# Two pairs of slot buffers, one form of scatter for all groups, and the late queries' sums on VectorE

**Profiler page.** How to read it: one execution, slowest core, us unless ns; L and a number is a source line. 1 busy time by engine, 2 the same in 40 slices (tenths; PEclk the granted TensorE clock), 3 DMA queues, 4 the chain that set the end, 5 groups by cost and what they waited for, 6 DMA issues and landing times.

```text
span 1491.5 us, 22320 instructions
## 1 busy us (share of the span) xinstructions
PE 1435.8 (96%) x7508; PEld 1212.7 (81%) x7509; DVE 653.9 (44%) x1451; ACT 615.9 (41%) x1036; POOL 383.5 (26%) x374
## 2 busy tenths in 40 slices
PE   6999999989988889999999999999999999999997
PEld 5768787777876778888989888899889888898886
DVE  7535666567887562211633521155323331253111
ACT  5534554266876553222523521255423422253222
POOL 4202232236765522102113111022202112021111
PEclk9999999999998989999999999999999999999999
DMA  9410221229648675112523512156514422052112
GB/s 205 62 60 29 85 94 48 85 77 170 184 110 214 140 207 120 15 28 27 156 85 82 141 58 42 13 156 170 133 28 105 98 71 42 7 139 65 20 36 28
DMA packets 82214, 135.63 MB, mean 91 GB/s; under 512 B 32594, under 2 KB 32722, under 8 KB 81140
## 3 DMA queue, kind: packets, MB, share of 16 engines
q1 hardware_dynamic: 64532, 97.67, 24.3%
q0 software_dynamic: 17632, 37.30, 13.3%
HBM read 94.42 MB, written 40.53 MB: 90 GB/s over the span
## 4 chain that ended last, share of the span: by engine, by line
PE 85%; DVE 4%; DMA 3%; POOL 3%; issue 2%; ACT 2%; another core or an unknown queue 1%; SPq 0%; POOLq 0%; DVEq 0%; ACTq 0%
PE pg L1065 16%; PE pg L1067 16%; PE pg L1066 16%; PE pj L1065 9%; PE pj L1067 9%; PE pj L1066 9%; PE pt L1472 2%; POOL slot_table L644 2%; PE pj L1304 1%; PE pg L1270 1%; PE pg L1332 1%; PE pt L1086 1%; DMA out_rows<-ost,etab 1%; DMA slot_table<-pack,dest 1%
## 5 line engine op out<-in xcount | busy, mean ns | idle before, releaser
L1065 PE MATMUL pg<-xe_hi,w_hi 128*128 128x512 f32 (+2 forms) x1152 | 402.7, 350 | 8.9 <-DVE xe_lo L1548 8.9
L1066 PE MATMUL pg<-xe_lo,w_hi 128*128 128x512 f32 (+2 forms) x1152 | 401.9, 349 | 0.0
L1067 PE MATMUL pg<-xe_hi,w_lo 128*128 128x512 f32 (+2 forms) x1152 | 401.8, 349 | 0.0
L2022 DVE TENSOR_TENSOR hp<-gl,pg 128x512 f32<-128x512 f32 x136 | 93.5, 688 | 574.2 <-ACT gl L1036 562.7
L746 POOL DMA_INDIRECT out_rows<-ost,etab x62 | 98.2, 1584 | 725.3 <-ACT ost L1020 357.6
L1065 PEld LDWEIGHTS pg<-xe_hi,w_hi 128*128 128x128 f32 x1152 | 219.5, 191 | 34.7 <-issue 8.1
L1066 PEld LDWEIGHTS pg<-xe_lo,w_hi 128*128 128x128 f32 x1152 | 219.5, 191 | 25.1
L1067 PEld LDWEIGHTS pg<-xe_hi,w_lo 128*128 128x128 f32 x1152 | 219.4, 190 | 25.0
L1036 ACT ACTIVATE gl<-pg 128x512 f32<-128x512 f32 x136 | 81.4, 598 | 367.6 <-PE pg L1067 363.9
L1065 PE MATMUL pj<-w_hi,hg_hi 128*128 128x512 f32 x448 | 177.6, 397 | 0.0
L1066 PE MATMUL pj<-w_lo,hg_hi 128*128 128x512 f32 x448 | 174.8, 390 | 0.0
(11 more groups left out here) (269 smaller groups left out, 2048.4 us busy)
## 6 DMA issues: line engine op xcount, KB each, us to landing
stage<-w SPq DMA_DIRECT2D x96, 512.0 KB
xr<-x SPq DMA_DIRECT2D x8, 1024.0 KB, 9.1
out_rows<-xr SPq DMA_DIRECT2D x8, 1024.0 KB
x_rows<-xn SPq DMA_DIRECT2D x8, 1024.0 KB
x_in<-x SPq DMA_DIRECT2D x7, 1024.0 KB, 5.3
x_rows<-zrow POOLq DMA_DIRECT2D x1, 2304.0 KB
late_xT<-xT_hi SPq DMA_DIRECT2D x2, 1024.0 KB, 3.9
late_xT<-xT_lo SPq DMA_DIRECT2D x2, 1024.0 KB, 6.0
```

The lines of the kernel that those rows point to most:

```text
L1065: nc.tensor.matmul(o, lh, rh, start=start, stop=False)
L1066: nc.tensor.matmul(o, lh, rl, start=False, stop=False)
L1067: return nc.tensor.matmul(o, ll, rh, start=False, stop=stop)
L2022: v.tensor_tensor(hp[j % 2][:], gl[j % 2][:], pg[:, 2 + j % 2, :], ALU.mult).then_inc(s_hp, 1)
```

**Starting point.**

| | us |
|---|---|
| median of 3 runs (1490.76 to 1492.77) | 1492.74 |
| the profiled execution, its own time | 1493.58 |
| its span in the profile | 1491.5 |
| TensorE matmuls busy | 1435.8 (96%) |
| VectorE busy | 653.9 (44%) |
| ScalarE busy | 615.9 (41%) |
| GpSimd busy | 383.5 (26%) |

**Computes.**

```python
def _layernorm(x, axis=-1, eps=1e-05): ...
# x (2, 2048, 512) f32; ctx (2, 77, 512); 8 heads of 64; 8 experts, top 2, CAP = 1280 rows each
def attn(x):                     # linear attention, feature map elu + 1
    Q, K, v = fm(x @ Wq + bq), fm(x @ Wk + bk), x @ Wv + bv
    KV = einsum('nshd,nshv->nhdv', K, v / L)
    Z = 1.0 / (einsum('nlhd,nhd->nlh', Q, K.sum(axis=1)) + 1e-6)
    return einsum('nlhd,nhdv,nlh->nlhv', Q, KV, Z) * L
def xattn(q_in, ctx, mask):      # one small head, scores normalised, head tiled 16 times
    s = (q_in @ Wq + bq) @ (ctx @ Wk + bk).T / sqrt(512)
    s = (s - mean(s)) / (std(s, ddof=1) + 1e-8) + where(mask, -1e-32, 0)
    return tile(softmax(s) @ (ctx @ Wv + bv), 16) @ Wout + bout
def ffn(h):                      # routed experts
    top_v, top_i = top_k(h @ Wg.T, 2); gates = softmax(top_v)
    pos = position of each (token, choice) within its expert, in order; keep = pos < CAP
    batch[e, pos] = h[token]     # rows sorted by expert
    a, b = split(batch @ W1); y = (gelu(a) * b) @ W2
    out[token] += gate * keep * y[expert, pos]
x = x + attn(layernorm(x)); x = x + xattn(layernorm(x), ctx, mask); return x + ffn(layernorm(x))
```

**Patch.** The slot and pack buffers exist twice, each pair with its own semaphore, and a group waits only for the scatters of two groups before. The last group uses the same form: its gates are made before its scatter, and one set of eight scatters writes token and gate together; its exponential stands ahead of the experts' first Gelu on ScalarE. The second set of eight gate scatters and the second load of the first expert's table are gone; that table is loaded in two parts, the first four tiles first. GpSimd issues six, then two scatters of the group before, and all eight of the last group behind its last normaliser. The sixteen sums of the late queries are made by VectorE, at four places of its order.

```diff
--- before.py
+++ after.py
@@ -157,12 +157,9 @@
     pe_ = keep("pe_", [P, TI, TOPK])
     kept = keep("kept", [P, TI, TOPK])
     slot = keep("slot", [P, TI, TOPK])
-    dest = keep("dest", [P, TI * TOPK], U32)
-
-    dest_tok = keep("dest_tok", [P, TI * TOPK], U32)
-    pack_last = keep("pack_last", [P, TI * TOPK, 2], U32)
-    dest_gate = keep("dest_gate", [P, TI * TOPK], U32)
-    pack = keep("pack", [P, TI * TOPK, 2], U32)
+    dest = [keep(f"dest{b}", [P, TI * TOPK], U32) for b in range(2)]
+
+    pack = [keep(f"pack{b}", [P, TI * TOPK, 2], U32) for b in range(2)]
     cnt = keep("cnt", [1, EX])
     more = keep("more", [1, 2, EX])
     need_t = keep("need_t", [1, EX])
@@ -360,9 +357,8 @@
         s_pos = sem("positions_psum_ready")
         s_posev = sem("positions_copied")
         s_dest = sem("slots_ready")
-        s_scat = sem("slots_written")
-        s_gates = sem("last_gates_ready")
-        s_gscat = sem("last_gates_written")
+        s_scat = [sem(f"slots_written{b}") for b in range(2)]
+        s_zero = sem("spare_rows_zeroed")
         s_out = sem("x2_stored")
         s_x3 = sem("x3_stored")
         s_meta = sem("meta_ready")
@@ -371,6 +367,7 @@
         s_w_hi = sem("w_hi_ready")
         s_w_lo = sem("w_lo_ready")
         s_etab = sem("expert_table_loaded")
+        s_etab_first = sem("first_chunk_table_loaded")
         s_etc = sem("expert_table_copied")
         s_xg0 = [sem(f"first_rows_gathered{i}") for i in range(CHUNKS[0])]
         s_xg = sem("rows_gathered")
@@ -389,7 +386,6 @@
         x_g = x.rearrange("(g i p) d -> g p i d", g=GROUPS, i=TI, p=P)
         out_g = out[0:N, :].rearrange("(g i p) d -> g p i d", g=GROUPS, i=TI, p=P)
         x3_g = x3d[0:N, :].rearrange("(g i p) d -> g p i d", g=GROUPS, i=TI, p=P)
-        table_words = table.rearrange("t (w o) -> (t w) o", o=1)
         table_t = table[0:TRASH, :].rearrange("(t p) w -> p t w", p=P)
         XATTN_LOADS, WOUT_LOADS, WQ_LOADS, WV_LOADS = 7, 5, 2, 2
 
@@ -478,7 +474,8 @@
                     first_pieces(range(STG))
                 if g == SOON:
 
-                    sp.wait_ge(s_scat, 16 + 16 * TI * TOPK * SOON)
+                    for b in range(2):
+                        sp.wait_ge(s_scat[b], 16 * TI * TOPK * (SOON // 2))
                     sp.dma_start(etab_soon[:], table_t[:, 0:SOON_TILES]).then_inc(s_etab, 16)
                 sp.wait_ge(s_x2t, (g + 1) * TI)
                 sp.dma_start(out_g[g], xr[g % 4][:]).then_inc(s_out, 16)
@@ -500,13 +497,13 @@
                     sp.wait_ge(s_out, 16 * (g + 1))
                     sp.dma_start(xr[g % 4][:], x_g[g + 4]).then_inc(s_xr[g % 4], 16)
             first_pieces(range(STG + 6, WP))
-            sp.wait_ge(s_scat, 16 + 16 * TI * TOPK * GROUPS)
-            sp.dma_start(etab_next[:], table_t[:, SOON_TILES:SOON_TILES + ET]).then_inc(s_etab, 16)
-
-            for i in range(CHUNKS[0]):
-                sp.wait_ge(s_xg0[i], 16)
-            sp.wait_ge(s_gscat, 16 * TI * TOPK)
-            sp.dma_start(etab_next[:], table_t[:, SOON_TILES:SOON_TILES + ET]).then_inc(s_etab, 16)
+            for b in range(2):
+                sp.wait_ge(s_scat[b], 16 * TI * TOPK * (GROUPS // 2))
+
+            sp.dma_start(etab_next[:, 0:CHUNKS[0], :], table_t[:, SOON_TILES:SOON_TILES + CHUNKS[0]]
+                         ).then_inc(s_etab_first, 16)
+            sp.dma_start(etab_next[:, CHUNKS[0]:ET, :], table_t[:, SOON_TILES + CHUNKS[0]:SOON_TILES + ET]
+                         ).then_inc(s_etab, 16)
             with sp.Fori(1, EX) as e:
                 for s in range(WP):
                     if s == STG // 2:
@@ -605,16 +602,7 @@
                 if s == 1:
 
                     p.dma_start(x3d[SOON * GT:N + P, :].rearrange("(r p) d -> p r d", p=P),
-                                zrow[:].unsqueeze(1).to_broadcast([P, (N + P - SOON * GT) // P, D])).then_inc(s_scat, 16)
-
-            def late_q(jobs):
-
-                for s in jobs:
-                    pool.wait_ge(s_lfeat, s + 1)
-                    if s == 0:
-                        pool.wait_ge(s_o, TI)
-                    p.tensor_tensor(qT[s // KC][:, s % KC, :], fe[s % 2][:], frl[s % 2][:],
-                                    ALU.add).then_inc(s_fmq, 1)
+                                zrow[:].unsqueeze(1).to_broadcast([P, (N + P - SOON * GT) // P, D])).then_inc(s_zero, 16)
 
             def rstd_1(g):
 
@@ -638,12 +626,9 @@
             def scatter(g, columns):
                 pool.wait_ge(s_dest, g + 1)
                 for c in columns:
-
-                    to, at, words = ((table, dest, pack[:, c, :]) if g < GROUPS - 1 else
-                                     (table_words, dest_tok, pack_last[:, c, 0:1]))
                     p.indirect_dma_start(
-                        out=to, out_offset=bass.IndirectOffsetOnAxis(ap=at[:, c:c + 1], axis=0),
-                        in_=words, in_offset=None).then_inc(s_scat, 16)
+                        out=table, out_offset=bass.IndirectOffsetOnAxis(ap=dest[g % 2][:, c:c + 1], axis=0),
+                        in_=pack[g % 2][:, c, :], in_offset=None).then_inc(s_scat[g % 2], 16)
 
             def gather_soon():
 
@@ -662,41 +647,26 @@
                         out=out, out_offset=bass.IndirectOffsetOnAxis(ap=etab_soon[:, i, 0:1], axis=0),
                         in_=ost[i][:], in_offset=None, compute_op=ALU.add).then_inc(s_add, 16)
 
-            def scatter_last_gates():
-                pool.wait_ge(s_gates, 1)
-                for c in range(TI * TOPK):
-                    p.indirect_dma_start(
-                        out=table_words, out_offset=bass.IndirectOffsetOnAxis(ap=dest_gate[:, c:c + 1], axis=0),
-                        in_=pack_last[:, c, 1:2], in_offset=None).then_inc(s_gscat, 16)
-
-            late_q(late(-1, 0))
             rstd_1(0)
             pool.wait_ge(s_init, 16)
-            pool.wait_ge(s_scat, 16)
+            pool.wait_ge(s_zero, 16)
             pool.wait_ge(s_add, 16)
             sigma(0)
-            late_q(late(-1, 1))
             for g in range(GROUPS):
                 if g >= 1:
-
-                    scatter(g - 1, range(0, TI * TOPK // 2 - 1))
-                    late_q(late(g - 1, 1))
-                    scatter(g - 1, range(TI * TOPK // 2 - 1, TI * TOPK - 2))
-                late_q(late(g - 1, 2))
+                    scatter(g - 1, range(0, TI * TOPK - 2))
                 if g + 1 < GROUPS:
                     if g >= 1:
                         scatter(g - 1, range(TI * TOPK - 2, TI * TOPK))
                     rstd_1(g + 1)
-                late_q(late(g, 0))
                 if g + 1 == GROUPS:
                     scatter(g - 1, range(TI * TOPK - 2, TI * TOPK))
-                    scatter(g, range(TI * TOPK // 2))
                 norm3(g)
                 if g + 1 < GROUPS:
                     sigma(g + 1)
                 if g == SOON:
                     gather_soon()
-            scatter(GROUPS - 1, range(TI * TOPK // 2, TI * TOPK))
+            scatter(GROUPS - 1, range(TI * TOPK))
 
             def gather(src_tab, t0, tiles):
                 for i in range(tiles):
@@ -706,19 +676,18 @@
                     ).then_inc(s_xg, 16)
 
             pool.wait_ge(s_meta, 1)
-            pool.wait_ge(s_etab, 32)
+            pool.wait_ge(s_etab_first, 16)
             pool.wait_ge(s_x3, 16 * GROUPS)
             pool.wait_ge(s_xet, SOON_TILES)
             for i in range(CHUNKS[0]):
                 p.indirect_dma_start(
                     out=xg[:, i, :], out_offset=None, in_=x3d,
                     in_offset=bass.IndirectOffsetOnAxis(ap=etab_next[:, i, 0:1], axis=0)).then_inc(s_xg0[i], 16)
-            scatter_last_gates()
             pool.wait_ge(s_out, 16 * GROUPS)
             add_soon()
             for i in range(CHUNKS[0]):
                 pool.wait_ge(s_xg0[i], 16)
-            pool.wait_ge(s_etab, 48)
+            pool.wait_ge(s_etab, 32)
             with pool.Fori(0, EX) as e:
                 count = pool.value_load(meta[0:1, 0, bass.ds(e, 1)], min_val=0, max_val=CAP)
                 tb = pool.value_load(meta[0:1, 1, bass.ds(e, 1)], min_val=SOON_TILES, max_val=EX * ET + SOON_TILES)
@@ -733,7 +702,7 @@
 
                     wait_alone(pool, s_xet, tb + 4 * c + CHUNKS[c])
                     if from_next:
-                        wait_alone(pool, s_etab, 16 * (e + 4))
+                        wait_alone(pool, s_etab, 16 * (e + 3))
                         gather(etab_next, 0, tiles)
                     else:
                         gather(etab, 4 * (c + 1), tiles)
@@ -962,8 +931,8 @@
                 if g == GROUPS - 2:
                     for s in range(2):
                         split(0, s)
+                gate_exp(g)
                 if g + 1 < GROUPS:
-                    gate_exp(g)
                     score_exp(g + 1)
                     late_q(late(g, 1))
 
@@ -990,7 +959,6 @@
                     act.wait_ge(s_out, 16 * (GROUPS - 1))
                 if 4 <= j < FJ:
```

(45 more changed lines are left out.)

**After the run.** The edit hardly moved the run time (-0.41%).

| | before | after |
|---|---|---|
| median of 13 runs, us | 1492.77 (1490.76 to 1496.48) | 1487.86 (1484.38 to 1490.49) |
| ratio after to before | | 0.9959, 95% interval [0.9948, 0.9969] |
| profiled execution, its own time, us | 1493.58 | 1484.38 |
| its span, us | 1491.5 | 1482.7 |

The kernel became 0.41% faster, about 4.9 us.

What follows compares the result with a forecast made beforehand. TensorE was taken to bound the kernel nearly everywhere, with the last group as the path that counts. 3 us at the first expert's start and 1 us in early groups gave 1489 us, 8 times in 10 from 1484.5 to 1495.

Steps and rivals of the forecast that it cites:

- TensorE bounds the middle groups, so moving the sums and doubling the buffers gives little there: Fused stage, middle groups: TensorE busy 22.57 of 22.70 us, VectorE 5.3 us free, so moved sums and slot buffers give little.
- The 1 us that was allowed for two early groups: Two early groups in which VectorE comes late: 1 us gain allowed for moved sums and slot buffers.
- The last scatter waits for its gates and ends 2 us later: Last group: gates needed first, so last scatter starts at 495.7 instead of 493.63; table and gathers about 2 us later.
- its estimate: Last group: normaliser, 1.2 us split, gates and packing done at an estimated 486.7 us, then eight scatters about 1.28 us apart.
- The exponential of the last gates delays the first Gelu by 2.5 us, mostly hidden: First expert: the gate's exponential delays the first Gelu by some 2.5 us, mostly hidden.
- ScalarE's waits at the hand-over go when the gate scatters go: Last group: if these waits (2.11 us for one copy) go, first expert starts about 523.7 instead of 526.85, 3 us less.
- The sum: Whole kernel: 3 us at the first expert's start plus 1 us of the early groups, giving 1489 us.
- The strongest way to the other side: Last group: ScalarE's waits have another cause and stay, the later scatter adds its 2 to 3 us: 1495 us.

**Why the prediction was right, and where its sum was off.**

The main cause of the 4.9 us is the eight gate scatters that no longer run while the work passes to the first expert. In the kernel before, the last group's gates went into the table in eight small indirect DMAs of their own, behind the gathers of the first expert's rows. With eight equal scatters into an unused table put back behind the first gathers, the changed kernel took 1493.4 us, the time of the kernel before (ratio 1.0001 [0.998, 1.0022]). With the scatters left out of the kernel before, it took 1486.06 us (0.9941 [0.9917, 0.9965]). Four row tiles are gathered for the first expert's first chunk and transposed by TensorE, two and two. From the transposes of row tiles 2 and 3 to those of the next chunk, the profiled kernels split cleanly: 35.91 us (before), 35.95 (spare scatters put back) and 35.96 (two pairs and moved sums alone) with scatters there, and 27.69 us without (the changed kernel, the changed kernel with the sums back on GpSimd, and the kernel before with its gate scatters left out). The totals agree more closely than their parts: with the spare scatters TensorE began the first expert sooner than before (6.13 us behind the transposes, 8.91 before, 2.84 changed), and more was lost behind that, where weights and the next rows came late as well. So the cost of the scatters is shown, and its division between the held-up copies and GpSimd's lateness is not.

- **TensorE bounds the middle groups, so moving the sums and doubling the buffers gives little there.** Right: a group took 22.68 us before and 22.63 us after. The 1 us that was allowed for two early groups was not found: their stretch took 44.46 us before and 44.28 after. The two pairs and the moved sums alone took 1494.19 us (0.9987 [0.9964, 1.001]), and the changed kernel with the sums back on GpSimd took 1484.41 us (0.9935 [0.9914, 0.9957]). An effect of 1 us is below what these intervals can show, and below what single profiles can: from the groups' first transposes to the first product of the early row tiles, 182.79 us before, the same code took 189.29 us in the profile with the gate scatters left out behind it.
- **The last scatter waits for its gates and ends 2 us later.** Right in kind; the size is not settled. The last scatter began at 495.98 us, and 495.7 was forecast, by some luck: the first came 0.7 us before its estimate, and the eight stood 1.43 us apart on average instead of 1.28. From TensorE's first product for the two early row tiles, which the experts begin with, to the transposes of tiles 2 and 3 it took 42.82 us instead of 39.87: 2.95 us. The first transposes came 2.09 us later in that stretch (34.38 us from its start, 32.29 before), and TensorE then began the second tile's products at a granted clock of 0.50 (1.00 before), 0.43 us apart instead of 0.23. Over all profiles that length was on average 1.5 us more with the changed last scatter (42.05 against 40.57 us), with one of the five as short as 39.69.
- **The exponential of the last gates delays the first Gelu by 2.5 us, mostly hidden.** Right as far as the profiles tell. It came 8.44 us behind TensorE's first product instead of 5.24, 3.2 us later, and TensorE waited 1.7 us for VectorE's multiplication behind it. The row gathers still ended last, by 1.54 us of wait (1.53 before), so this cost lay beside the later table and not on top of it.
- **ScalarE's waits at the hand-over go when the gate scatters go.** Right, and worth more than the sum had it. The stretch behind became 8.22 us shorter. TensorE's wait ahead of the first expert fell by 6.08 us (7.88 to 1.80). The expert's first products took 1.42 us less (24.70 to 23.28), and TensorE's idle time ahead of the next chunk's transposes, for which the profile names no releaser, fell by 0.72 us (2.29 to 1.57).
- **The sum.** The forecast had 3 us at the first expert's start and 1 us in the early groups. To that start these profiles give 6.08 less 2.95, so 3.1 us, as forecast; behind it came 2.1 us more, from TensorE's clock and the idle time ahead of the next chunk, which were in no term. The 1 us of the early groups, which was in the sum, does not show. The two errors partly cancel, so that 1489 us lies so near to 1487.86 is in part luck.
- **The strongest way to the other side, that ScalarE's waits have another cause and stay.** It fell with the run that left the scatters out of the kernel before: the copies then followed at once.

The clock shows in the busy time by stretch, where the last three columns are the granted clock, the DMA share and GB/s; before, and then after:
```profile
525.00:528.00 3.00, 1.15 (x5) 1.15 (x6) 0.69 (x1) 0.60 (x1) 0.00 (x0) 0.50 0.93 155
528.00:531.00 3.00, 3.00 (x19) 3.00 (x18) 0.00 (x0) 1.28 (x1) 1.57 (x1) 0.65 0.88 287
```
```profile
525.00:528.00 3.00, 3.00 (x27) 3.00 (x27) 0.69 (x1) 0.60 (x1) 0.20 (x1) 1.00 0.25 14
528.00:531.00 3.00, 3.00 (x27) 3.00 (x27) 1.67 (x3) 2.09 (x3) 1.14 (x2) 1.00 1.05 328
```
After 7.88 us without work TensorE started at 0.50, the lower level of 1.2 GHz; after 1.80 us it started at 2.4 GHz.

Two more rivals fall. The changed kernel loads no new ScalarE table at the first expert any more; but the kernel before without its gate scatters still does, for 1.28 us, and took the same 27.69 us. The second load of the first expert's table is gone too; but the spare scatters brought the whole loss back without it.

How the scatters hold the others up stays open. Two more changes to the changed kernel were run once each. Plain additions on GpSimd in the scatters' place (1503.53 us) left the copies undisturbed (1.80 us of wait). Eight scatters put one step later, behind the first two row additions (1496.17 us), left the hand-over alone and held up ScalarE's Gelus (6.22 and 5.96 us): the waits go where the scatters are in flight. They are not a matter of a full DMA system. Before, in the stretch of the first copies:
```profile
516.00:522.00 6.00, 2.98 (x18) 2.28 (x16) 0.00 (x0) 0.69 (x1) 4.78 (x5) 1.00 0.02 0
```
The DMA engines were busy 2% of that time. The Trainium skill ("Trainium Kernel Development and Optimization", section "Key Constraints") says that DMAs issued from several engines run on the same 16 DMA engines and interleave; with 2% of their time used, that sharing by itself does not make the 2 us gaps. Nor do loads of code: in the three kernels with scatters at the hand-over no packet of the DMA queues for instructions started from the first of these scatters to the expert's first product. With the scatters one step later two did, at 531.2 and 539.5 us, so there it is not excluded.

What came late can be named: TensorE's signal. The trace records when a semaphore rises. Before, the transposes of row tiles 2 and 3 are recorded to end at 518.54 and 518.98 us, and the semaphore on which ScalarE's copies wait rose for them at 522.53 and 525.37 us. With the scatters one step later, two signals of TensorE's products came 2.08 and 5.77 us behind the recorded end, while ScalarE's own signals to VectorE in that time took 0.03 us or less. In the four profiles without scatters there no recorded signal of TensorE came more than 0.11 us late from 505 to 552 us. As the ends of matmuls are modelled, the trace cannot tell whether the signal was late or the work itself.

**What to carry to other kernels.**

Look at what runs on the side while the main engine passes from one stage to the next: work that is off the path by its data can still hold up the short dependent copies there, and here it cost 8 us. A second pass of many small indirect writes, added to start the next stage some 1.5 to 3 us earlier, cost more than it gave; one later pass that writes everything was better. After such a gap, price the clock and the wait behind it too, not the idle time alone.

**What the runs showed of the hardware.**

Eight indirect DMAs of 128 entries of 4 bytes, issued 1.28 us apart, went with waits of ScalarE whose releaser the profile calls "remote": 2.13 and 2.24 us between two copies before, up to 6.22 us, TensorE's own work in it included, where they ran under the Gelus. At and behind the hand-over such waits appeared in all four profiles with the scatters and in none of the four without. In the groups from 361 to 429 us, where GpSimd issues the same number of scatters of 8 bytes an entry, the kernel before had none. The label is not bound to the gate scatters, though. The changed kernel had two such waits in these groups, 3.08 and 1.71 us, ahead of the late queries' feature maps at 362.88 and 408.50 us, each within 1.2 us of the end of eight scatters in a row. With the sums back on GpSimd, where they stand between the scatters, there was none in these groups, and one of 3.14 us at 499.15 us, 0.9 us behind the last group's eight in a row. Whether it is the unbroken row of scatters that matters was not tried.

An indirect DMA's span on GpSimd says little of its data: the last scatter's was 0.97 us, and what it wrote was waited for 7.93 us from its start. The Trainium skill ("Perfetto Trace Analysis", section "DMA Instruction — SWDGE (GPSIMD)") says that the profiler's end there is the end of making the descriptors, not of moving the data; this trace agrees.

GpSimd's lateness reached the weights through the sync engine's order: 28 additions, 0.54 us apart, ahead of a copy of a small table, ended in a wait of ScalarE of 7.96 us for weights that do not depend on that table.
